# A layer kernel whose first loads are reordered and cut, whose tables join the order of work, and whose first snapshot moves ahead of a lower part

## The diff under test

The first loads are ident, positions and frequencies (a semaphore of their own), then tile 0 of x, then of each read-weight channel only the 32 partitions that are used, then tile 1, the gains, the mask, the q, k and v weights, and the other tiles. The weights of the write-back follow behind the third pair of measured weights. The rotary tables, the 32 x 32 unit and the mask become stages `angle`, `eye` and `mask` of the scheduler's order. In the feed-forward layer the first snapshot of a bank is taken by ScalarE ahead of the last lower part of the turned rows. The ranks (`RANK`), some assumed durations and the landing times are new, and the filler products are placed anew: 67 in all where there were 78.

```diff
-LOADED = {("front", 0, 0): 6.0, ("front", 1, 0): 8.0, ("front", 2, 0): 19.0, ("front", 3, 0): 21.0, ("front", 4, 0): 27.0,
-          ("front", 5, 0): 29.0, ("diag", 0, 0): 14.0, ("front", 0, 13): 17.0, ("diag", 1, 0): 25.0}
+LOADED = {("angle", 0, 0): 3.4, ("eye", 0, 0): 3.4, ("front", 0, 0): 5.9, ("diag", 0, 0): 7.0, ("front", 1, 0): 8.3,
+          ("mask", 0, 0): 8.6, ("front", 0, 12): 8.6, ("front", 0, 13): 10.6, ("front", 2, 0): 12.0, ("front", 3, 0): 13.3,
+          ("diag", 1, 0): 14.1, ("front", 4, 0): 15.4, ("front", 5, 0): 16.8, ("measure", 3, 0): 27.2}
...
+        if part == 14 and t == 0:
+            after("angle", 0, 2)
...
+    elif stage == "diag":
+        after("eye", 0, 0)
...
-    free_at = {"PE": 0.0, "DVE": 0.0, "ACT": 0.0, "POOL": 0.0, "SP": 40.0}
+    free_at = {"PE": 0.0, "DVE": 0.0, "ACT": 0.0, "POOL": 0.0, "SP": 16.0}
...
 LULLS = {
     ('front', 0, 4): (14, 0, ('front', 0, 11)),
-    ('front', 0, 6): (14, 0, ('front', 0, 11)),
-    ('front', 0, 11): (13, 0, ('front', 0, 11)),
+    ('front', 0, 6): (4, 0, ('front', 0, 11)),
+    ('front', 1, 4): (10, 0, ('front', 0, 11)),
+    ('front', 0, 11): (3, 0, ('front', 0, 11)),
     ('front', 0, 13): (1, 2, ('front', 0, 13)),
...
-            sp.dma_start(ident[:, :], d["ident"]).then_inc(ld_const, 16)
-            sp.dma_start(cmask, d["cmask"]).then_inc(ld_const, 16)
-            sp.dma_start(pos_i[:, :], d["pos"]).then_inc(ld_const, 16)
-            sp.dma_start(inv[:, :], d["inv_freq"]).then_inc(ld_const, 16)
-            sp.dma_start(gb[:, :, :, :], d["gb"]).then_inc(ld_const, 16)
-            for t in range(TPB):
+            sp.dma_start(ident[:, :], d["ident"]).then_inc(ld_first, 16)
+            sp.dma_start(pos_i[:, :], d["pos"]).then_inc(ld_first, 16)
+            sp.dma_start(inv[:, :], d["inv_freq"]).then_inc(ld_first, 16)
+
+            def read_weights(n, ld):
+
+                for c in range(C):
+                    rows = slice(32 * c, 32 * c + 32)
+                    sp.dma_start(w_in[n][rows, c, :, :], d[f"w_in{n}"][rows, c]).then_inc(ld, 16)
+
+            for t in range(TPB + 2):
                 sp.dma_start(x_at(t), d["x"][t]).then_inc(ld_x[t], 16)
-                if t == 1:
-                    sp.dma_start(w_in[0], d["w_in0"]).then_inc(ld_win0, 16)
+                if t == 0:
+                    read_weights(0, ld_win0)
+                elif t == 1:
+                    sp.dma_start(gb[:, :, :, :], d["gb"]).then_inc(ld_const, 16)
+                    sp.dma_start(cmask, d["cmask"]).then_inc(ld_const, 16)
                     sp.dma_start(wqkv[:, :, :], d["wqkv"]).then_inc(ld_wqkv, 16)
-            sp.dma_start(w_in[1], d["w_in1"]).then_inc(ld_win1, 16)
-            for t in (TPB, TPB + 1):
-                sp.dma_start(x_at(t), d["x"][t]).then_inc(ld_x[t], 16)
-            for n, ld in enumerate((ld_wr0, ld_wr1)):
-                sp.dma_start(wcat[n][:, :, :], d[f"wcat{n}"]).then_inc(ld, 16)
-                sp.dma_start(bias_ab[n][:, :], d[f"bias_ab{n}"]).then_inc(ld, 16)
-                sp.dma_start(dut[n][:, :], d[f"dut{n}"]).then_inc(ld, 16)
+                elif t == 3:
+                    read_weights(1, ld_win1)
...
+                    if t == PARTS - 1:
+                        for k, ld in enumerate((ld_wr0, ld_wr1)):
+                            sp.dma_start(wcat[k][:, :, :], d[f"wcat{k}"]).then_inc(ld, 16)
+                            sp.dma_start(bias_ab[k][:, :], d[f"bias_ab{k}"]).then_inc(ld, 16)
+                            sp.dma_start(dut[k][:, :], d[f"dut{k}"]).then_inc(ld, 16)
...
+                    pe.wait_ge(masks, 2)
...
-            pe.wait_ge(ld_const, 80)
-            pe.wait_ge(masks, 2)
+            pe.wait_ge(ld_first, 48)
+            pe.wait_ge(masks, 1)
...
+                    else:
+                        act.wait_ge(ld_const, 32)
...
+                    if t == TPB:
+                        act.wait_ge(rope_ok, 1)
+                        act.wait_ge(masks, 2)
+                        act.wait_ge(diags, 1)
...
+            def snapshot(j):
+
+                act.wait_ge(products, made["p1", j])
+                if j >= PAIR:
+                    act.wait_ge(c22, j - 1)
+                act.activation(snap[j % PAIR][:, :], x_bank[j % PAIR], ACT.Copy).then_inc(sn1, 1)
...
+                    if t == TPB - 1:
+                        phase_one_over(act)
+                        snapshot(0)
...
-            act.wait_ge(angle, 1)
-            act.activation(whole_sin, ang, ACT.Sin)
-            act.activation(half_sin, ang, ACT.Sin, scale=0.5).then_inc(sines, 1)
-            act.preload_act_table_set(LN_EXP)
-            act.wait_ge(consts, 8)
-            act.wait_ge(ld_const, 80)
...
+                if stage == "angle":
+                    act.wait_ge(angle, 1)
+                    act.activation(whole_sin, ang, ACT.Sin)
+                    act.activation(half_sin, ang, ACT.Sin, scale=0.5).then_inc(sines, 1)
+                    act.preload_act_table_set(LN_EXP)
+                    act.wait_ge(consts, 8)
+                elif stage == "front":
...
+                elif task == "sn1" and j:
+                    snapshot(j)
...
+            def angles(part):
+
+                if part == 0:
+                    magic = float(1.5 * 2 ** 23)
+                    chained(dve.tensor_copy(posf[:, :], pos_i[:, :]))
+                    chained(dve.tensor_tensor(ang, posf[:, :].unsqueeze(2).to_broadcast([P, TILES, HALF]),
+                                              inv[:, :].unsqueeze(1).to_broadcast([P, TILES, HALF]), ALU.mult))
+                    chained(dve.tensor_scalar(turns, ang, float(1 / (2 * np.pi)), magic, ALU.mult, ALU.add))
+                    chained(dve.tensor_scalar(turns, turns, -magic, None, ALU.add))
+                    for some in two_pi_parts():
+                        chained(dve.scalar_tensor_tensor(ang, turns, -some, ang, ALU.mult, ALU.add))
+                    dve.tensor_scalar(ang, ang, 3.1415925, -3.1415925, ALU.min, ALU.max).then_inc(angle, 1)
+                else:
+                    dve.wait_ge(consts, 8)
+                    dve.wait_ge(sines, 1)
+                    chained(dve.tensor_tensor(half_sin, half_sin, half_sin, ALU.mult))
+                    for n in range(2):
+                        dve.tensor_scalar(rcos[:, :, n, :], half_sin, -2.0, 1.0, ALU.mult, ALU.add)
+                        a = dve.tensor_scalar(rsin[:, :, n, :], whole_sin, 2.0 * n - 1.0, None, ALU.mult)
+                    a.then_inc(rope_ok, 1)
+
+            dve.wait_ge(ld_first, 48)
             dve.tensor_copy(unit[:, :], ident[:, :]).then_inc(masks, 1)
-            dve.tensor_copy(maskb[:, :], cmask).then_inc(masks, 1)
-            for n in range(2):
-                dve.tensor_scalar(eyer[:, n, :], ident[:, :], 1.0 - 2.0 * n, None, ALU.mult).then_inc(eye_ok, 1)
-            magic = float(1.5 * 2 ** 23)
-            chained(dve.tensor_copy(posf[:, :], pos_i[:, :]))
-            chained(dve.tensor_tensor(ang, posf[:, :].unsqueeze(2).to_broadcast([P, TILES, HALF]),
-                                      inv[:, :].unsqueeze(1).to_broadcast([P, TILES, HALF]), ALU.mult))
-            chained(dve.tensor_scalar(turns, ang, float(1 / (2 * np.pi)), magic, ALU.mult, ALU.add))
-            chained(dve.tensor_scalar(turns, turns, -magic, None, ALU.add))
-            for part in two_pi_parts():
-                chained(dve.scalar_tensor_tensor(ang, turns, -part, ang, ALU.mult, ALU.add))
-            dve.tensor_scalar(ang, ang, 3.1415925, -3.1415925, ALU.min, ALU.max).then_inc(angle, 1)
-            dve.wait_ge(consts, 8)
-            dve.wait_ge(sines, 1)
-            chained(dve.tensor_tensor(half_sin, half_sin, half_sin, ALU.mult))
-            for n in range(2):
-                dve.tensor_scalar(rcos[:, :, n, :], half_sin, -2.0, 1.0, ALU.mult, ALU.add)
-                a = dve.tensor_scalar(rsin[:, :, n, :], whole_sin, 2.0 * n - 1.0, None, ALU.mult)
-            a.then_inc(rope_ok, 1)
-            dve.wait_ge(rope_ok, 1)
-            chained(dve.tensor_tensor(eye[:, :], ident[:, 0:32], ident[:, 32:64], ALU.add))
-            chained(dve.tensor_tensor(eye[:, :], eye[:, :], ident[:, 64:96], ALU.add))
-            dve.tensor_tensor(eye[:, :], eye[:, :], ident[:, 96:128], ALU.add).then_inc(eyes, 1)
             for engine, stage, t, part in order:
                 if engine != "DVE":
                     continue
-                if stage == "diag":
+                if stage == "angle":
+                    angles(part)
+                elif stage == "eye":
+                    chained(dve.tensor_tensor(eye[:, :], ident[:, 0:32], ident[:, 32:64], ALU.add))
+                    chained(dve.tensor_tensor(eye[:, :], eye[:, :], ident[:, 64:96], ALU.add))
+                    dve.tensor_tensor(eye[:, :], eye[:, :], ident[:, 96:128], ALU.add).then_inc(eyes, 1)
+                elif stage == "mask":
+                    dve.wait_ge(ld_const, 32)
```

(202 more changed lines are left out.)

81 lines of the change are left out of this document (7 added, 74 removed).

## The program it belongs to

```python
def rat_read(res, W, gamma, beta, num_outputs):      # W: (256, num_outputs, 4)
    y = jnp.einsum('blhc,hoc->bloh', res.reshape(b, l, 256, 4), W)
    ...                                              # normalised over h, times gamma, plus beta
hidden = rat_write(x, attention(rat_read(layernorm(x), attn_read_w, ..., 3), qkv_w, pos), ...)
...                                                  # rope(q, pos), rope(k, pos), causal softmax, 16 heads of 16
mlp_in = rat_read(hidden, mlp_read_w, ..., 2)
hidden = rat_write(hidden, silu(gate) * up, ...)
# feed-forward: each weight w is used as base + mean(|w - base|) * sign(w - base)
out = x2 + (silu(h @ w1.T) * (h @ w3.T)) @ w2.T
```

## The kernel as it stood

| what | value |
|---|---|
| median time | 1198.4 us |
| profiled execution, its own time | 1198.74 us |
| its span | 1197.0 us |
| TensorE matmul busy | 1162.5 us (97%) |
| VectorE busy | 944.9 us (79%) |
| ScalarE busy | 714.4 us (60%) |
| GpSimd busy | 367.9 us (31%) |
| mean granted TensorE clock | 0.997 of full speed |
| TensorE idle ahead of 33 us | 9.1 us |
| TensorE busy in 550 to 1100 us | 550 of 550 us |
| filler products, all of the kernel | 78, of them 44 ahead of 33 us |

### One profiled run, no edit

How to read it: one execution, slowest core, us unless ns; L and a number is a source line. 1 busy time by engine, 2 the same in 40 slices (tenths; PEclk the granted TensorE clock), 3 DMA queues, 4 the chain that set the end, 5 groups by cost and what they waited for, 6 DMA issues and landing times.

```text
span 1197.0 us, 17179 instructions
## 1 busy us (share of the span) xinstructions
PE 1162.5 (97%) x6218; PEld 909.0 (76%) x6218; DVE 944.9 (79%) x1279; ACT 714.4 (60%) x1017; POOL 367.9 (31%) x441
## 2 busy tenths in 40 slices
PE   6998899999999999999999999999999999999998
PEld 4765565657777787888888888888888888888887
DVE  6878899788989688777877778777885687888764
ACT  3887776867778566665666556565663433333342
POOL 2333534444543424443344424353330000000000
PEclk8999999999999999999999999999999999999999
DMA  8377796645431566687667867678756968752332
GB/s 354 135 272 284 272 342 217 233 180 189 159 104 55 194 187 223 220 271 244 198 220 231 281 189 250 193 247 265 220 184 233 358 230 288 254 201 91 104 132 97
DMA packets 99064, 257.37 MB, mean 215 GB/s; under 512 B 9362, under 2 KB 23972, under 8 KB 98468
## 3 DMA queue, kind: packets, MB, share of 16 engines
q1 hardware_dynamic: 94948, 241.59, 56.0%
q0 software_dynamic: 4032, 14.68, 6.9%
HBM read 214.81 MB, written 41.42 MB: 214 GB/s over the span
## 4 chain that ended last, share of the span: by engine, by line
PE 79%; DVE 12%; ACT 5%; issue 3%; DMA 1%; POOL 1%; SPq 0%; ACTq 0%; DVEq 0%
PE pair L1572 30%; PE quad L1572 12%; PE quad L1619 11%; PE pair L1619 11%; DVE negwide L2182 3%; PE pair L1553 2%; PE quad L1516 1%; PE quad L1506 1%; ACT prob L1830 1%; DVE wr_q L2235 1%; PE pair L1479 1%; DVE inner L2370 1%; ACT sgate L2001 1%; PE quad L1553 1%; PE quad L1521 1%
## 5 line engine op out<-in xcount | busy, mean ns | idle before, releaser
L2551 POOL TENSOR_TENSOR raw_w<-raw_w,raw_base 128x256 f32<-128x256 f32 x224 | 197.6, 934 | 187.1 <-DMA raw_base<-in_mean_w 187.1
L2095 ACT ACTIVATE split<-grid 128x1024 fp32r<-128x1024 f32 x98 | 104.0, 1061 | 160.8 <-PE pair L1619 147.7
L2493 DVE TENSOR_TENSOR split<-grid,split 128x1024 fp32r<-128x1024 f32 x98 | 119.7, 1224 | 61.8 <-ACT split L2095 61.6
L1619 PE MATMUL quad<-split 128*128 128x512 f32 x588 | 149.3, 389 | 0.5 <-DVE hid L2500 0.5
L1619 PE MATMUL pair<-split 128*128 128x512 f32 x588 | 149.2, 389 | 0.0
L1619 PEld LDWEIGHTS quad<-split 128*128 128x128 f32 x588 | 110.3, 188 | 23.7 <-DVE split L2493 0.9
L1619 PEld LDWEIGHTS pair<-split 128*128 128x128 f32 x588 | 110.3, 188 | 23.0
L2274 DVE TENSOR_TENSOR ring_lo<-raw_base,ring_hi 128x1024 fp32r<-128x1024 f32 x56 | 71.6, 1279 | 31.4 <-ACT ring_hi L2040 25.6
L1572 PE MATMUL pair<-t_b_hi,ring_hi 128*128 128x512 f32 x224 | 88.6, 396 | 0.4 <-ACT snap L2059 0.4
L1572 PE MATMUL pair<-t_b_lo,ring_hi 128*128 128x512 f32 x224 | 87.8, 392 | 0.0
L1572 PE MATMUL pair<-xnT_hi,ring_hi 128*128 128x512 f32 x224 | 87.5, 391 | 0.3 <-ACT xnT_lo L1921 0.3
(11 more groups left out here) (331 smaller groups left out, 2760.6 us busy)
## 6 DMA issues: line engine op xcount, KB each, us to landing
raw_w<-in_w SPq DMA_DIRECT2D x56, 512.0 KB, 5.7
raw_base<-in_mean_w SPq DMA_DIRECT2D x56, 512.0 KB, 7.0
grid<-h_blocks SPq DMA_DIRECT2D x49, 512.0 KB, 3.7
late<-in_mean_w SPq DMA_DIRECT2D x28, 512.0 KB, 7.5
late<-in_w POOLq DMA_DIRECT2D x28, 512.0 KB, 6.7
grid<-in_mean_w SPq DMA_DIRECT2D x28, 512.0 KB, 4.7
h_blocks<-work SPq DMA_DIRECT2D x42, 256.0 KB, 2.8
ctxw<-in_w SPq DMA_DIRECT2D x20, 512.0 KB, 4.1
```

The lines of the kernel that those rows point to most:

```text
L1619: a = pe.matmul(into[t], found[:, a, t * P:(t + 1) * P], found[:, b, :], start=p == 0 and n == 0 and q < 4, stop=p == PAIRS - 1 and n == 2 ...
L2095: act.activation(splits[n % RINGS][:, 0:2, :], operands(n), ACT.Copy).then_inc(a_hi, 1)
L2493: dve.tensor_tensor(found[:, 2:4, :], operands(n), found[:, 0:2, :].bitcast(F32), ALU.subtract).then_inc(a_lo, 1)
L2551: a = pool.tensor_tensor(w[:, some], w[:, some], base[:, some], ALU.subtract)
```

## A guess before measuring

The prediction took TensorE to bound the kernel, with almost all its loss ahead of 400 us. Head 6.5, plus snapshot 1, minus imperfect fits 1, gives 6.5 us: 1198.4 becomes 1191.8 us, range 1187.5 to 1196.3.

## Measured

The edit hardly moved the run time (-0.43%).

| | before | changed |
|---|---|---|
| median time | 1199.41 us (6 runs, 1197.93 to 1202.35) | 1194.92 us (6 runs, 1192.28 to 1195.57) |
| ratio | | 0.9957, 95% interval 0.9941 to 0.9974 |
| profiled execution, its own time | 1198.74 us | 1194.99 us |
| its span | 1197.0 us | 1193.2 us |

The account below looks back on a forecast made before the run.

Parts of the forecast that it names:

- The head: Start of the kernel: first read product at about 13.5 to 14.5 us instead of 20.55, 6 to 7 us earlier; next turn as much or more.
- The ten fillers that were counted as gone: Ahead of the turn of the first read product: ten filler products fewer, so the turn gains as much or a little more.
- The smaller number of filler products: Ahead of the first read product: only four fillers stand there, named within the 6 to 7 us gain.
- The smaller loads of the read weights: In the first loads: 0.4 MB of read weights instead of 1.5 MB, and 0.25 instead of 1 MB later; no separate time given.
- The head's gain reaches the end: Behind the head: TensorE idles little and VectorE is nearly full in 150 to 200 us, but all engines start earlier.
- imperfect fits of the new order: In the middle, whose order is drawn up anew: a loss of about 1 us.
- The snapshot: Start of the gated layer: TensorE waits 1.7 us once; taking it ahead of the 1.0 us lower part returns about 1 us.
- The sum: Whole kernel: 6.5 + 1 - 1 = 6.5 us gained, so 1198.4 becomes 1191.8 us.
- The strongest way to the slower side: Attention stretch, VectorE nearly full: new order opens waits of 10 us despite the head's gain, then 1202 us; chance of slower 0.05.

## Review

### Why the prediction came close, and which of its terms was off

The main cause of the gain is the earlier start of the first tile: TensorE starts the first read product 7.2 us and the turn of its result 6.5 us earlier. The main cause of the gain being 4.5 us and not over 8 is the new order of the work behind 35 us: with the new head and snapshot but the old order, the kernel took 1190.4 us (0.9937 of before, interval 0.9922 to 0.9952), against 1194.9 for the changed kernel (0.9957). By the medians the order costs 4.5 us, by the ratios 2.4.

- The head, forecast 6 to 7 us at the first read product and as much or more at the turn: measured 7.2 and 6.5. Right in size at the read product, partly by luck: the statistics start at 6.86 us and not at 6, and the diagonals follow them by 2.5 us and not by 3.3, because only one tile's statistics stand ahead of them where there were two. The turn gained less than the read product and not more. The ten fillers that were counted as gone stand elsewhere in the same stretch: 13 filler products run between the read product and the turn, as before. And VectorE takes up another tile's statistics (16.99 to 18.54 us) ahead of the step that the turn waits for, which starts 0.66 us after GpSimd has its input ready, where it was 0.03.
- The smaller number of filler products was named in passing as a reason for the earlier head; it was more than half of it. With nothing but 4 and 3 fillers instead of 14 and 13 in the kernel before, the read product came 4.05 us earlier and the kernel took 1196.9 us, 1.8 under before. The remaining 3.2 us at the read product go with the diagonals, which end at 13.19 instead of 16.03 us, and with the statistics, which start 2.0 us earlier; this is read from the trace, and no run takes the two apart. The smaller loads of the read weights, which the forecast named too, are no part of it that shows: with whole weights, the kernel kept its time (0.9954 of before against 0.9957) and the read product came at 13.80 us, 0.5 later.
- The head's gain reaches the end, because the engines behind it all start earlier: right as a mechanism. With the old order of the middle a lead of 6.96 us at the turn was still 6.19 us at 388 us, though VectorE is 93% busy from 120 to 200 us there. The smaller lead of the kernel with fewer fillers alone was not handed on so well: 3.4 us at the turn, 2.5 at 392 us.
- About 1 us lost to imperfect fits of the new order: this is the term that was mis-sized. By the times the order costs 2 to 4.5 us. In the trace of the changed kernel 4.4 us of the lead are lost between the turn and 392 us: TensorE is 2.9 us more idle than before and 1.5 us longer busy. Part of it is a clock that the forecast did not think of: granted 0.83 in 200 to 210 and in 345 to 355 us, where the kernel before and the one with the old order have 1.00. The same 16 products took 7.01 us at half clock and 5.32 at full clock, so one such stretch costs 1.7 us. Another execution of the same order, with one such stretch (at 132 us) in place of two, lost only 1.1 us of its lead and was 3.5 us further at 389 us; the old order lost 0.8. Yet when fillers in four gaps kept the mean clock at 0.999, the median fell only from 1194.9 to 1194.1 us. That the order costs time is shown; how much, and how it divides between the clock, its own waits and the fillers' own time, stays open.
- The snapshot, forecast 1 us as the length of the lower part of 1.0 us: the whole gap closed. TensorE's first product with the turned rows follows at once (392.65) where it stood 1.69 us, and the lead grows by 1.8 to 1.9 us there, in every trace with the early snapshot. In the time of the changed kernel this can't be seen by itself: with the snapshot put back it took 1194.2 us, with runs that scatter over 5.8 us.
- The sum: forecast 6.5 + 1 - 1 (which from 1198.4 gives 1191.9, not 1191.8); measured in the profiled run 6.5 + 1.9 - 4.4 - 0.1 (behind the boundary) = 3.9, against 3.8 by the spans, and 4.5 by the medians. Two terms of opposite sign were too small, and part of the miss cancelled; what is left is 2 us less than forecast.
- The strongest way to the slower side was that the new order opens waits of 10 us in the attention stretch. It does open waits (those of TensorE for VectorE's tile `negwide` in the middle are 6.3 us where they were 2.9), but small ones, and together with the clock they took 4.4 us and not 10.

### What to carry to other kernels

A new order that comes with a new head is a second change: splice the old order behind the new head before taking both. Here the new head and snapshot alone were worth 8.7 us by the medians and with the new order 4.5. Filler products sized for one arrival time become the last wait when something else moves: look at what ended last ahead of the first real product, not at how busy the engine was. And a gap of TensorE costs more than its length when the clock falls behind it (1.7 us more in the case that could be compared), so a lead has to be followed from landmark to landmark, product by product, until it is lost.

### What the runs showed of the hardware

- The clock fell to half behind short gaps. In the changed kernel the last idle time of TensorE ahead of the fall at about 202 us is 0.58 us, ahead of the one at about 349 us 1.65. That the gaps caused the falls is not shown: in another execution of the same order the same gap of 1.65 us, at 346.6, had no fall behind it, nor had one of 0.49 us at 200.7. Timeline of the changed kernel, TensorE:

```profile
201.20 0.73 PE L1538 MATMUL quad<-big 32*128 32x256 f32 x8 [0.58 <-DVE negwide L2218]
```

  The Trainium skill, TensorE: Matmul & The Clock Gate, section A second HAM failure mode: psum-queue depth-cycling, tells of a kernel in which short idle times between groups of matmuls make the clock swing between its two levels. This trace agrees in kind, with 0.99 as the mean clock from 60 to 400 us.
- The same instructions up to the boundary gave falls at different places in two executions (two falls in one, at 202 and 349 us; one in the other, at about 133 us), and their TensorE was 3.5 us apart at 389 to 392 us. One trace of such a kernel isn't its median.
- One load of 1.5 MB over 128 partitions in place of four loads of 32 partitions each hardly delayed the work: VectorE waited 1.45 us for it ahead of the diagonals, and the first read product moved by 0.5 us for 1.1 MB more.
